# Causal attention on eight cores: the second chunk's keys and queries are loaded ahead of the first row of maxima, from two queues

## The edit

The load of the second chunk no longer stands in SyncE's program behind `rows(1)`. SyncE waits for the projections' stores and the cleared query tile and issues the six query loads ahead of `rows(0)`. The six key loads move to ScalarE's queue, right behind the fill of that chunk's key tile and ahead of the fills of the third and fourth.

```diff
@@ block.sync
+                first.wait_stores(sp)
+                sp.wait_ge(q_cleared[1], 1)
+                load_halves(sp, qst[1], Q_HALVES, scr.q, 1, q_loaded[1])
                 for g, (c, n) in enumerate(cells):
                     rows(g)
-                    if g == 1:
-                        first.wait_stores(sp)
-                        load(1)
                     if g == NQ * OWN_CHUNK + 2:
@@ block.scalar
                     nc.scalar.activation(as_pairs(kst[c][:, :, :]),
                                          first.fill_keys(c).to_broadcast([P, HP * CH // 2]), ACT.Copy
                                          ).then_inc(k_cleared[c], 1)
+                    if c == 1:
+                        act.wait_ge(k_cleared[1], 1)
+                        load_halves(act, kst[1], K_HALVES, scr.k, 1, k_loaded[1])
```

## What the kernel has to compute

```python
xn = layernorm(x)                                  # x: (4, 2048, 256) float32, 16 heads of 16
q, k = split(xn @ W_attn); v = xn                  # scores = q k^T / sqrt(d), causal
y = softmax(scores) @ v
e = v[:, :, 1:] - y[:, :, :-1]
qa = -leaky_relu(-q[1:] * scale, 0.02); ka = sigmoid(0.02 * (xn[:-1] @ W_k2) * scale)
y2 = tril(qa @ ka^T) @ e                           # shifted down by one row
x = x + merge(y) @ W_proj + merge(y2) @ W_proj + ffn(xn)   # ffn: a gated squared-relu block
```

## Where the time went without the edit

| what | value |
|---|---|
| times of 3 runs | 558.06, 559.61, 572.82 us; median 559.61 |
| span of the profiled execution | 557.8 us on core 2, 552.6 to 557.8 us over the cores |
| TensorE busy | 494.5 us (89%) |
| VectorE busy | 439.7 us (79%) |
| ScalarE busy | 326.1 us (58%) |
| GpSimd busy | 51.2 us (9%) |
| mean DMA rate | 52 GB/s |

### Profiler output for the unedited kernel

The page is one execution under the profiler, slowest core; times in us unless marked ns, Lnnn a source line. Parts: engine busy times, 40 slices in busy tenths (PEclk is TensorE's granted clock), DMA queues, the critical chain, the costliest instruction groups (busy, mean ns, idle before and its releaser), DMA issues. The chain is left out here.

```text
span 557.8 us, 10960 instructions; the slowest of 8 cores (552.6 to 557.8 us)
## 1 busy us (share of the span) xinstructions
PE 494.5 (89%) x4108; PEld 197.9 (35%) x4108; DVE 439.7 (79%) x1165; ACT 326.1 (58%) x412; POOL 51.2 (9%) x106
## 2 busy tenths in 40 slices
PE   0969998797899999899999999999899998997997
PEld 0545766132323233222222132322322222434885
DVE  2477282986989999999999999999999995213674
ACT  1165443444546776677676767688687887783000
POOL 1731000200010100030000000000000000211222
PEclk9979999567969999999999999999999999999999
DMA  8326931144101600000704000000200001402001
GB/s 202 99 76 207 209 114 38 39 64 72 40 16 34 107 19 4 19 21 2 114 2 153 0 2 2 2 1 1 79 0 2 2 1 35 137 1 78 12 20 48
DMA packets 29158, 28.88 MB, mean 52 GB/s; under 512 B 3505, under 2 KB 28338, under 8 KB 29106
## 3 DMA queue, kind: packets, MB, share of 16 engines
q1 hardware_dynamic: 26626, 24.26, 17.9%
q10 hardware_dynamic: 1840, 1.84, 1.1%
q0 software_dynamic: 640, 2.10, 1.0%
HBM read 16.52 MB, written 11.54 MB: 50 GB/s over the span
## 5 line engine op out<-in xcount | busy, mean ns | idle before, releaser
L1322 ACT ACTIVATE prob<-score 128x1024 f32<-128x1024 f32 (+3 forms) x320 | 271.3, 895 | 120.5 <-PE score L1194 69.1
L1347 DVE TENSOR_REDUCE pmax<-slot 128x1 f32<-128x512 f32 x384 | 239.4, 682 | 7.5 <-PE slot L1159 7.1
L1159 PE MATMUL slot<-kst,qst 64*128 64x512 f16 (+3 forms) x640 | 188.6, 368 | 25.3 <-DVE pmax L1342 7.2
L1187 PE MATMUL score<-qst,kst 64*128 64x512 f16 (+3 forms) x640 | 151.5, 356 | 2.4 <-ACT prob L1322 2.1
L1210 PE MATMUL acc<-prob,val 128*17 128x512 f32 (+3 forms) x1280 | 151.9, 547 | 0.2 <-ACT yraw L1303 0.2
L1159 PEld LDWEIGHTS slot<-kst,qst 64*128 64x128 f16 x640 | 50.4, 95 | 207.2 <-DVE pmax L1347 126.0
L1342 DVE CUSTOM_DVE_ANT_0 sums<-slot,mask_qk 128x256 bf16<-128x256 f32 (+3 forms) x256 | 111.0, 485 | 5.2 <-PE slot L1159 2.8
L1187 PEld LDWEIGHTS score<-qst,kst 64*128 64x128 f16 x640 | 38.2, 95 | 22.8 <-ACT prob L1322 11.4
L1194 PE MATMUL score<-mask_kq,pick 64*128 64x64 f16 x512 | 44.5, 196 | 0.0
L1194 PEld LDWEIGHTS score<-mask_kq,pick 64*128 64x128 f16 x512 | 34.8, 99 | 11.5 <-issue 1.6
L1210 PEld LDWEIGHTS acc<-prob,val 128*17 128x17 f32 x1280 | 21.6, 96 | 36.3 <-issue 31.7
(11 more groups left out here) (156 smaller groups left out, 358.5 us busy)
## 6 DMA issues: line engine op xcount, KB each, us to landing
kst<-k_scratch SPq DMA_DIRECT2D x24, 128.0 KB, 4.2
qst<-q_scratch SPq DMA_DIRECT2D x24, 128.0 KB, 5.9
x_all<-x_in SPq DMA_DIRECT2D x4, 512.0 KB, 9.7
xn_scratch<-xn SPq DMA_DIRECT2D x4, 512.0 KB, 5.3
q_scratch<-part SPq DMA_DIRECT2D x8, 256.0 KB, 3.3
k_scratch<-part SPq DMA_DIRECT2D x8, 256.0 KB, 2.9
y_scratch<-yt POOLq DMA_DIRECT2D x8, 256.0 KB, 2.3
earlier<-y_scratch SPq DMA_DIRECT2D x3, 512.0 KB, 4.9
```

Source lines behind the costliest of these rows:

```text
L1159: last = nc.tensor.matmul(slot[w % SLOTS][:, at:at + wd], qst[c % BUFS][rows_of(h), column(n, h), P * i:P * (i + 1)], kst[seg][rows_of(h), ...
L1187: last = nc.tensor.matmul(score[half][:, e, 0:wd], keys, qst[c % BUFS][rows_of(h), column(n, h), t0:CH], start=True, stop=not diag)
L1322: nc.scalar.activation(prob[(2 * b + half) % (2 * PROBS)][:, :, 0:wd], score[half][:, :, 0:wd], ACT.Exp, scale=by).then_inc(exp_done, 1)
L1347: last = nc.vector.tensor_reduce(dst, src, AX.X, ALU.max)
```

## Forecast, written ahead of the run

Early in the attention stage readiness, not work, was taken as the bound: TensorE waits for loads. Gains of 3.4 us (halt) and 2.5 us (clock) less a 2.5 us bill give 3.4 us less: 556.2 us, between 552.5 and 560 us.

## Timing with the edit

Faster: a run takes 0.71% less time than it did.

| | before | changed |
|---|---|---|
| median time, 20 runs each | 560.16 us | 556.31 us |
| lowest time | 558.06 us | 554.40 us |
| ratio to before, 95% interval | | 0.9929 [0.9908, 0.9950] |
| span of the profiled execution, slowest core | 557.8 us | 553.2 us |

The change is worth 0.7%, some 4 us. The three stretches that answer to the earlier trace rows are these, all of core 2. First ScalarE's timeline: the key loads stand between the first fill and the other two.

A forecast was written before the change was run, and what follows sets the result against it.

The forecast's parts named there:

- The old halt: TensorE's wait for the second chunk's last queries, until 132.30 us: it goes with the loads early, 3.4 us gained.
- The loads: Second chunk's 1.57 MB at about 145 GB/s take 11 us, all there at about 115 us, well before 129 us.
- The half clock behind that halt: About 6 us of TensorE work at clock 0.50 after the halt: 2.5 us counted as coming back.
- The bill: First cell's row of maxima lands 1 to 3 us late, TensorE halted at half clock: 2.5 us lost with consequences.
- a queue with 11 us of loads in it: Reason for the late first row: issued at 108.69 us into a queue already holding these loads; first scores wait.
- ScalarE's six issues: They cost ScalarE 2.7 us, inside its 6.60 us idle before its first exponential, so nothing on the path.
- The strongest way to the other side: First row lands behind every load, 4 us halt, clock falls anyway near 130 us: 561 us; no separate chance given.

## Looking back

### Why the prediction was right

It forecast 556.2 us and the kernel took 556.31 us; before, the same number of runs gave 560.16 us. That the two agree to 0.1 us is luck: the forecast took 3.4 us off a median of 559.61 us, and the measured gain is 3.85 us off 560.16 us. The main cause of the gain is that TensorE no longer halts for the second chunk's queries. That halt was 3.2 to 4.0 us on every core, and the half clock behind it lasted about 6 us. With either half of the load moved early alone, so that no row of maxima meets it for long, the second cell of the attention ends 5.7 us sooner, counted from the stage's start (35.3 us against 40.95 us). The changed kernel gains 4.05 us there, since it pays for a new halt.

Point by point:

- The old halt, foreseen at 3.4 us, was 3.6 us in the mean of the cores, and it went entirely. The loads, foreseen to be done at about 115 us at 145 GB/s, had their last packet at 113.24 us.
- The half clock behind that halt, foreseen to give back 2.5 us, fits. From the end of the first cell to that of the second the kernel took 13.22 us before and 7.46 us after, 5.76 us less; without the halt's 3.6 us that leaves some 2.2 us. The split of the 5.76 us into halt and clock is worked out and was not isolated by a run. What the records show is a granted clock of 0.50 (1.2 GHz) with TensorE busy 2.00 of 2.00 us at 134 to 136 us before, and 1.00 (2.4 GHz) in the same stretch after. The Trainium skill's page "TensorE: Matmul & The Clock Gate", in its section "HAM oscillation — how this bites in real kernels", tells the same story for another kernel: a wait for a transfer lets the clock fall, and the work behind it starts at half rate. This trace agrees, with 3.35 us of halt on core 2 until 132.30 us, the clock at 0.95 at 130 to 132 us and at 0.50 at 132 to 134 us.
- The bill, foreseen at 2.5 us with the first row of maxima (the copy that the first product of queries and keys waits for) 1 to 3 us late, has about the right size. From its issue to the end of its last packet the row took 5.1 us in the mean of the cores, against 3.6 us before, and TensorE went on 1.8 us behind that packet, against 0.5 us. Together that is 2.8 us, and the first product comes 2.75 us later, with TensorE halted for 1.4 to 2.8 us. 1.7 us of it is left when the first cell ends. Kernels without that halt were ahead of the changed one by 1.6 us at the second cell and by 2.0 us at the fourth. Timed on one chip, the kernel with the queries alone early took 552.94 us and the changed kernel 556.85 us, with mean core spans 3.1 us apart. The foreseen 2.5 us lies between the traces' 2.0 us and the timed 3.1 us.
- The step of the prediction that was only half right is the reason given for the bill: a queue with 11 us of loads in it. With all loads issued by ScalarE and SyncE's queue empty but for the row, the row's first packet on core 2 still ran 4.6 us after its issue, where it takes 1.4 us with idle engines, and TensorE halted 3.5 us in the mean. What the row meets is the busy DMA engines. The Trainium skill's page "DMA: Bandwidth & Descriptors", section "Issuing engines are not separate DMA queues", says that transfers of all issuing engines end up on the same 16 DMA engines and interleave there. The common engines agree with this run; an even interleaving would have let the row's 32 packets through sooner than between 112.67 and 114.33 us, as the loads ended at 114.42 us. Why they ran so late is open.
- That ScalarE's six issues cost nothing on the path held: 2.84 us, with 6.35 us of idle time left before its first exponential. With the keys alone early, where no late row hides them, 3.65 us were still left.
- The strongest way to the other side was a row that lands only behind every load, a halt of 4 us, and a clock that falls near 130 us all the same. The first of these came true: on every core the row's last packet ended within 0.4 us of the loads' last. But the row was complete only 1.5 us later than before, the halt was 2.3 us in the mean, and at 126 to 136 us the granted clock was 1.00 on every core. When SyncE issued all twelve loads early, the halt was 3.9 us in the mean and the time 0.9978 [0.9935, 1.0021] of that before, with the clock again at 1.00 at 126 to 136 us: the bill can eat nearly all that the change earns.

One thing stays open. With only the keys early the trace has the same clean stage as with only the queries early (35.28 and 35.29 us at the second cell), yet its timed ratio is 0.9936 [0.9905, 0.9968] against 0.9874 [0.9843, 0.9905], the latter from few runs. The intervals meet at their ends, and the two were timed on different chips. The profiled execution of the first was its shortest: its mean core span was 549.7 us, where all its executions have 551.3 us. So its trace does not show where the others lost time, and no cause is shown.

### What to carry to other kernels

When a load is moved ahead of time, look at which small transfer on the path is issued while it runs: a copy of four times 2 KB that TensorE waits for was complete only when the 1.57 MB of loads were, and TensorE went on 1.6 us behind the loads' last packet. Issuing all the loads from another engine did not help. Move only as much as is needed to be in time, here half of the load, so that each piece is over in time for the small copy: with the keys alone early their last packet ended 2.0 us after the copy was issued, and the copy was not late. And price a halt of TensorE with the slow clock behind it: ending a halt of 3.6 us was worth 5.7 us.

### What was not expected of the hardware

- A small transfer on a queue of its own waited for loads on another: on core 2 4.6 us from issue to first packet, against 1.4 us with idle DMA engines. It moved in the last 1.8 us of the loads. Behind its last packet TensorE waited 1.5 us in the mean of the cores, against 0.5 us.
- The load moved forward by a single row of maxima only handed the delay on, to the second row: each core halted 0.9 to 2.7 us there. The same mean halt, 2.3 us, cost more there than at the first row. TensorE had the full clock by then, and on six of the eight cores it fell to half for 3.4 us; these needed 8.6 us for the second cell, the other two 7.5 us.
